# New orders of the parts, 992 fillers instead of 1418, 50 instead of 24 in front, and three small moves of work

### Which function is being tuned?

```python
h = tok(x, W, b)                       # 64 image tokens per element, width 64
h = concat([h, txt], axis=1)           # T = 96 tokens
h = h + ssm_stack(layernorm(h))        # 4 layers of a linear state space model over the 96 tokens
h = h + moe(layernorm(h))              # 16 experts, 2 chosen for each token
h = h + causal_attention(layernorm(h)) # 8 heads
h = h + lstm(layernorm(h))             # 96 steps in order, each needs the last hidden state
# one step of lstm: i, g, o from x_t @ U + h @ V + b;  c = h*c + i*g;  h = o*tanh(c)
```

### What does the change do?

All the tables are new, `T0` goes from 112 to 125 slots (the slots before it have no fixed length), and the fillers of `FILLS` from 1418 to 992: ahead of the first step from 487 to 235, in the steps from 931 to 757 (by chunk of 16 steps from 168, 122, 137, 121, 172, 211 to 109, 93, 87, 81, 165, 222). `FILL_FIRST` is 50 instead of 24. The memset of `WU`, ahead of the load of the expert weights, goes from GpSimd to the head of VectorE's program and covers partitions 64 to 127 alone; the two memsets of `XF1` move there from VectorE's part `fix`. The centring of the query, key and value weights, one GpSimd instruction over all three, becomes three parts `ce0`, `ce1`, `ce2`. The waits of TensorE ahead of the first `x1` move into that part. The table `DVE_MID`, which says what VectorE does between the scan of a step and its product, names other parts.

```diff
-SSM_START = (0, 32, 38, 44, 50, 56)
-START = (0, 79, 95, 111, 127, 143)
-T0 = 112
...
-AT_WEIGHTS = 23
...
-DVE_MID = ("h1", "ga", "ks", "mix1", "gs", "ga_", "kn", "r0", "mix3", "fn", "fa")
-FILL_FIRST, FILL_LOAD, FILL_POWER = 24, 4, 6
...
+SSM_START = (0, 33, 39, 45, 51, 57)
+START = (0, 91, 107, 123, 139, 155)
+T0 = 125
...
+AT_WEIGHTS = 38
...
+DVE_MID = ("ka", "m1", "r1", "la", "mix1", "fa", "ga_", "m0")
+FILL_FIRST, FILL_LOAD, FILL_POWER = 50, 4, 6
...
@@ -329,8 +331,6 @@
             pool.wait_ge(S("cst"), 3)
             ln_power(pool, "a", 0)
             pool.memset(UF[:, :, D:], 0.0).then_inc(S("pad"), 1)
-            pool.memset(WU[:, :], 0.0).then_inc(S("wu0"), 1)
-
             pool.memset(AB[:, 0, :, 0], 0.0).then_inc(S("ab"), 1)
             pool.memset(AB[:, 0, :, 1], 1.0).then_inc(S("ab"), 1)
             pool.memset(AB[:, 1, :, 1], 1.0).then_inc(S("ab"), 1)
@@ -348,11 +348,12 @@
                 pool.wait_ge(S("ld_lay"), 16)
                 pool.tensor_tensor(HO[:, :, :], H[:, :, :], WL[:, LAY["boutr"]].unsqueeze(1).to_broadcast([128, NC, D]), ALU.add).then_inc(S("ho"), 1)
 
+            def centred(a):
+                pool.wait_ge(S("ld_att"), 16)
+                pool.tensor_tensor(wqkv[:, a, :, 1:D], wqkv[:, a, :, 1:D], wqkv[:, a, :, 0:1].to_broadcast([D, NH, D - 1]), ALU.subtract).then_inc(S("wq1"), 1)
+
             def first_heads():
-                pool.wait_ge(S("ld_att"), 16)
-                pool.tensor_tensor(wqkv[:, :, :, 1:D], wqkv[:, :, :, 1:D],
-                                   wqkv[:, :, :, 0:1].to_broadcast([D, 3, NH, D - 1]), ALU.subtract).then_inc(S("wq1"), 1)
-                pool.wait_ge(S("wq1"), 1)
+                pool.wait_ge(S("wq1"), 3)
                 pool.tensor_copy(wqkv[:, :, :, 0], wqkv[:, :, :, D]).then_inc(S("wq"), 1)
 
             def gate_weights():
@@ -394,7 +395,9 @@
                 if g == AT_WEIGHTS + 2:
                     gate_weights()
                 for part, c in stages(POOL_FIRST, POOL_SSM, POOL_AT, g):
-                    if part == "heads":
+                    if part in ("ce0", "ce1", "ce2"):
+                        centred(int(part[2]))
+                    elif part == "heads":
                         first_heads()
                     elif part == "ho":
                         residual()
@@ -609,6 +612,10 @@
 
         @block.vector
         def _(dve):
+            dve.memset(WU[D:128, :], 0.0).then_inc(S("wu0"), 1)
+            dve.memset(XF1[D:128, :, :], 0.0).then_inc(S("xf0"), 1)
+            dve.wait_ge(S("xf0"), 1)
+            dve.memset(XF1[D:D + 1, :, :], 1.0).then_inc(S("one"), 1)
             dve.wait_ge(S("wtk"), 1)
             dve.wait_ge(S("ld_tok"), 16)
             dve.tensor_copy(wtok[:, :], PS[:, 0, 0:2]).then_inc(S("wtk_o"), 1)
@@ -675,9 +682,6 @@
                     ln_sums(dve, "a", c, H[:, c, :])
 
             def fixed():
-                dve.memset(XF1[D:128, :, :], 0.0).then_inc(S("xf0"), 1)
-                dve.wait_ge(S("xf0"), 1)
-                dve.memset(XF1[D:D + 1, :, :], 1.0).then_inc(S("one"), 1)
                 dve.wait_ge(S("ld_id"), 16)
                 dve.tensor_copy(identb[:, :], ident).then_inc(S("idb"), 1)
 
@@ -1076,6 +1080,11 @@
                 i.then_inc(S("aw"), 1)
 
             def turn_x1(c):
+                if c == 0:
+                    pe.wait_ge(S("idb"), 1)
+                    pe.wait_ge(S("one"), 1)
+                    pe.wait_ge(S("ld_up"), 16)
+                    pe.wait_ge(S("ld_b2"), 16)
                 pe.wait_ge(S("f_n"), c + 1)
                 take(2, ("x1_f", c + 1))
                 pe.transpose(PS[0:D, 2, 0:128], X1[:, c, :], ident).then_inc(S("x1_t"), 1)
@@ -1218,11 +1227,6 @@
                     gates(t)
                 if g == AT_WEIGHTS:
                     weights()
-                if g == PE_FIRST["x1"]:
-                    pe.wait_ge(S("idb"), 1)
-                    pe.wait_ge(S("one"), 1)
-                    pe.wait_ge(S("ld_up"), 16)
-                    pe.wait_ge(S("ld_b2"), 16)
                 if t > TC and t % TC == 2:
                     turn_out(t // TC - 1)
                 for n, (part, c) in enumerate(stages(PE_FIRST, PE_SSM, PE_AT, g)):
```

More of the change, by code:

```diff
@@ L49 @@
 ATT, ATT_W = columns((("wq", NH * (D + 1)), ("wk", NH * (D + 1)), ("wv", NH * (D + 1)), ("wu", NH * D)))
-SSM_START = (0, 32, 38, 44, 50, 56)
-START = (0, 79, 95, 111, 127, 143)
-T0 = 112
+SSM_START = (0, 33, 39, 45, 51, 57)
+START = (0, 91, 107, 123, 139, 155)
+T0 = 125
 END = T0 + T
-AT_WEIGHTS = 23
-PE_SSM = dict(t1=18, s0=0, d1=12, t2=28, d2=23, s2=20, t0=7, s3=30, t3=38, d0=3, d3=33, s1=10)
-ACT_SSM = dict(c0=8, g0=3, g3=31, c2=27, g2=23, c3=38, c1=17, g1=12)
-DVE_SSM = dict(n1=14, n2=24, n0=5, E1=10, E0=0, b0=7, b1=17, v2=24, v0=6, b2=26, v1=14, E3=30, n3=34, b3=36, E2=20, v3=34)
@@ L61 @@
[L61 to L78, removed]
@@ L79 @@
-POOL_FIRST = dict(pn1=102, gb=65, g=80, k=81, w3=28, ho=13, hb=76, f=61, w0=0, w1=13, h2=80, l=104, heads=13, in3=8, pn0=95, w2=17)
-DVE_MID = ("h1", "ga", "ks", "mix1", "gs", "ga_", "kn", "r0", "mix3", "fn", "fa")
-FILL_FIRST, FILL_LOAD, FILL_POWER = 24, 4, 6
-FILLS = ((0, 0, 0, 1, 1), (0,), (0,), (0, 3), (0,), (0,), (0, 10, 12), (0, 0), (0, 24, 9), (0, 0, 0, 0, 9, 11, 0), (0,), (0, 0), (0,), (0, 0), (0, 0,
[14 rows of a table removed]
+AT_WEIGHTS = 38
+PE_SSM = dict(s0=2, t2=30, s3=32, s1=11, s2=21, d2=24, d0=3, t3=41, t0=9, t1=20, d1=14, d3=34)
@@ new lines @@
+ACT_SSM = dict(c1=21, g1=15, g3=37, c3=44, g0=4, c2=32, g2=26, c0=11)
+DVE_SSM = dict(b1=18, E0=0, n3=34, E3=30, v3=34, E2=21, b2=27, n2=24, v0=5, v2=24, n0=4, E1=10, n1=15, b0=6, v1=15, b3=36)
+POOL_SSM = dict(y0=14, w2=37, y2=33, w0=15, w3=45, y3=43, w1=26, y1=23)
+PE_AT = dict(sc1=41, sc3=43, pt0=44, up4=25, up7=31, dn2=32, gt=27, pt2=45, up2=22, up6=30, x1=18, up5=25, up0=19, x3=49, sc0=40, pt1=44, x2=38,
+             dn0=26, pt3=45, up1=20, z0=44, db=31, ao=47, xt0=39, dn1=27, dn3=32, sc2=42, up3=22, lg=21, wo=2, z1=46, u0=39, u1=39, xt1=40)
@@ new lines @@
+ACT_AT = dict(x3=49, e2=43, x2=38, x1=18, z0=46, pt1=45, relu1=24, pt0=44, relu2=28, gt=28, xt0=41, xt1=41, e0=41, u0=39, relu3=31, e1=42, u1=39,
+              th=24, z1=46, relu0=21, e3=43)
+DVE_AT = dict(ka=37, kn=37, m1=43, h1=3, r1=44, r0=42, la=48, ln=48, fs=4, mix1=30, gs=34, h3=47, fa=7, y=31, mix2=32, mix3=32, ga=21, ga_=35, gn=35,
+              ls=47, fn=7, m0=41, ks=36, mix0=29)
+POOL_AT = dict(red0=39, k=43, red1=40, h2=42, hb=36, pn1=54, pn0=53, f=13, l=55, gb=31, g=41)
+PE_FIRST = dict(up4=68, d2=12, t2=23, lg=61, pt3=116, d3=30, z1=117, s1=6, kl=12, q0=23, in2=7, up1=60, u0=96, up0=56, u1=96, pt2=114, z0=114, dn2=78,
+                up6=76, up7=76, x3=124, in1=4, t3=42, s2=10, in3=12, dn0=68, x2=94, xt0=96, up2=65, s0=3, dn1=71, x1=53, d1=6, kp3=3, q1=24, sc0=96,
+                dn3=78, q3=44, in4=15, sc1=96, up5=72, sc2=109, t1=7, pt0=110, d0=3, sc3=109, db=78, ao=121, s3=29, xt1=107, wo=46, up3=66, gt=69,
+                kp4=4, pt1=113, kp5=4, t0=4, q2=31, kp6=11)
@@ new lines @@
+ACT_FIRST = dict(g0=4, kp4=4, pt0=113, th=64, relu0=61, u0=96, kp5=8, in2=15, z0=118, z1=118, c2=26, c0=4, xt0=105, g2=15, e0=98, c3=38, g1=8, x2=95,
+                 kp3=2, g3=37, e1=104, relu2=74, c1=9, relu1=68, relu3=78, in4=16, kl=15, e2=112, pt1=117, x3=123, gt=82, xt1=105, x1=51, u1=97,
+                 e3=112)
+DVE_FIRST = dict(kl=19, y1=12, n1=12, E3=28, n0=2, E1=10, h1=44, n3=32, y2=15, kp6=15, r0=103, v3=34, ga_=84, gs=80, ks=90, b1=13, ka=91, kn=91,
+                 y3=28, fn=49, E2=13, E0=0, kp3=1, v1=12, in5=35, in1=2, gn=87, ga=61, b0=8, h3=116, fs=46, in2=6, v0=6, ln=123, y=79, in3=6, in4=12,
+                 y0=0, b2=27, kp4=6, red=79, fix=39, ls=117, m1=104, la=120, m0=95, mix1=73, fa=47, r1=104, n2=15, mix2=76, mix0=72, mix3=77, kp5=10,
+                 b3=35, v2=15)
@@ L99, in stages @@
+POOL_FIRST = dict(heads=39, k=98, pn0=117, w2=33, g=96, in3=5, f=58, ce0=3, l=128, ho=26, h2=97, pn1=120, ce1=6, ce2=32, w3=44, hb=86, w1=22, gb=74,
+                  w0=3)
+DVE_MID = ("ka", "m1", "r1", "la", "mix1", "fa", "ga_", "m0")
+FILL_FIRST, FILL_LOAD, FILL_POWER = 50, 4, 6
+FILLS = ((0,), (0,), (0,), (0, 0, 0, 0), (0, 0, 0, 27, 3), (0,), (0, 1, 0), (0, 30, 0), (0,), (0,), (0, 5), (0, 0), (0, 0, 10, 0), (0,), (0,), (0, 0),
[14 rows of a table added]
 def stages(first, ssm, others, g):
```

### What did one profiled run look like?

The page is one execution under the profiler, slowest core; times in us unless marked ns, Lnnn a source line. Parts: engine busy times, 40 slices in busy tenths (PEclk is TensorE's granted clock), DMA queues, the critical chain, the costliest instruction groups (busy, mean ns, idle before and its releaser), DMA issues.

```text
span 313.2 us, 10734 instructions; the slowest of 8 cores (307.9 to 313.2 us)
## 1 busy us (share of the span) xinstructions
PE 287.1 (92%) x4403; PEld 243.1 (78%) x4403; DVE 135.1 (43%) x638; ACT 126.1 (40%) x505; POOL 84.8 (27%) x210
## 2 busy tenths in 40 slices
PE   8999788899997989899989998998899889989996
PEld 7888677777785878787878877887778778868774
DVE  1423442344446132435553155526552764453332
ACT  2100111221321433266544455467537754664342
POOL 2302422334525131711350124313331242020000
PEclk9999959999999999999996599999999999987999
DMA  6540000000000000000000000000000000000000
GB/s 142 145 148 0 3 2 2 4 3 3 2 2 3 2 0 4 0 2 3 3 2 6 0 3 2 7 2 3 3 4 4 0 3 7 2 2 2 7 2 4
DMA packets 2798, 4.25 MB, mean 14 GB/s; under 512 B 1085, under 2 KB 2365, under 8 KB 2621
## 3 DMA queue, kind: packets, MB, share of 16 engines
q1 hardware_dynamic: 2318, 3.17, 4.0%
q10 hardware_dynamic: 432, 0.39, 0.5%
HBM read 3.37 MB, written 0.20 MB: 11 GB/s over the span
## 4 chain that ended last, share of the span: by engine, by line
PE 68%; DVE 12%; ACT 8%; issue 6%; POOL 5%; DMA 1%; DVEq 0%; POOLq 0%; ACTq 0%
PE PS L902 15%; PE PS L1193 9%; PE PS L1093 9%; PE PS L1112 4%; DVE Cc L782 3%; PE PS L1147 3%; PE PS L1053 2%; PE PS L1171 2%; PE PS L1127 2%; ACT Tc L564 2%; PE PS L952 2%; PE PS L1033 2%; POOL stats L242 2%; ACT AB L560 2%; DVE HX L787 2%
## 5 line engine op out<-in xcount | busy, mean ns | idle before, releaser
L902 PE MATMUL PS<-busy 128*128 128x128 bf16 x1418 | 108.0, 226 | 3.6 <-DVE E L692 3.6
L902 PEld LDWEIGHTS PS<-busy 128*128 128x128 bf16 x1418 | 86.9, 102 | 9.8 <-DVE E L692 4.4
L1193 PEld LDWEIGHTS PS<-HX,WM 128*64 128x64 f32 x384 | 30.9, 142 | 21.1 <-DVE HX L787 13.1
L782 DVE TENSOR_TENSOR_SCAN Cc<-AB 64x24 f32<-64x24 f32 x96 | 20.0, 209 | 61.0 <-ACT AB L560 60.4
L1193 PE MATMUL PS<-HX,WM 128*64 128x8 f32 x384 | 39.4, 211 | 7.2 <-DVE HX L787 6.3
L242 POOL TENSOR_TENSOR stats<-stats,mhalf 128x1 f32<-128x1 f32 x43 | 23.7, 555 | 57.2 <-DVE stats L237 57.2
L560 ACT ACTIVATE AB<-PS 64x16 f32<-64x16 f32 x96 | 17.9, 187 | 44.2 <-PE PS L1193 43.0
L1093 PE MATMUL PS<-XF,WU 128*128 128x128 f32 x192 | 31.2, 303 | 0.9 <-ACT HR L503 0.5
L1195 PE MATMUL PS<-HX,WM 128*64 128x8 f32 x192 | 27.8, 217 | 0.0
L1093 PEld LDWEIGHTS PS<-XF,WU 128*128 128x128 f32 x192 | 25.6, 203 | 2.2 <-issue 1.6
L564 ACT ACTIVATE Tc<-Cc 64x8 f32<-64x8 f32 x96 | 20.4, 213 | 10.0 <-DVE Cc L782 3.9
(11 more groups left out here) (182 smaller groups left out, 428.6 us busy)
## 6 DMA issues: line engine op xcount, KB each, us to landing
WM<-moew SPq DMA_DIRECT2D x1, 882.5 KB, 8.0
WU<-upw SPq DMA_DIRECT2D x1, 524.1 KB
WA<-attw SPq DMA_DIRECT2D x1, 518.0 KB, 8.7
XR<-xf SPq DMA_DIRECT2D x1, 384.0 KB, 7.9
WL<-layw SPq DMA_DIRECT2D x1, 256.0 KB, 6.1
WS<-ssmw ACTq DMA_DIRECT2D x1, 192.0 KB, 4.0
out<-O SPq DMA_DIRECT2D x6, 32.0 KB, 1.5
XR<-xf SPq DMA_DIRECT2D x1, 128.0 KB, 4.3
```

What stands on the lines that cost most here:

```text
L782: dve.tensor_tensor_scan(Cc[:, :, :].rearrange("p b k -> p (b k)"), ab[0], ab[1], 0.0, ALU.mult, ALU.add).then_inc(S("cc"), 1)
L902: mm(PS[:, 3, 384:512], busy[:, :], busy[:, :], start=False, stop=True, skip_group_check=True)
L1193: i = mm(PS[0:D, 0, g * NB:(g + 1) * NB], W3[:, g, :], HX[:, t, :], start=True, stop=True)
```

### What were the times without the change?

| what | before |
|---|---|
| median of 3 runs | 317.64 us (316.22 to 317.98) |
| profiled execution, its own time | 315.0 us |
| span of its slowest core | 313.2 us |
| spans of its 8 cores | 307.9 to 313.2 us |
| granted TensorE clock of that core, mean | 0.956 of full |
| busy: TensorE / VectorE / ScalarE / GpSimd | 287.1 / 135.1 / 126.1 / 84.8 us |
| fillers of line 902, TensorE busy with them | 1418, 108.0 us |
| fillers ahead of the first step / in the 96 steps | 487 / 931 |
| first and last scan of the recurrence (96 of them) start at | 129.5 and 309.9 us |
| GpSimd memset of `WU` | from 10.09 us, 1.81 us |
| GpSimd centring of the attention weights, one piece | 2.7 us |
| line 910, the first 24 fillers | from 0.98 us, 2.74 us |

### Faster or slower?

The kernel now needs 14.6% less time.

| what | before | after |
|---|---|---|
| median of 10 runs | 317.4 us (315.6 to 321.4) | 270.65 us (269.2 to 271.7) |
| ratio, 95% interval | | 0.854 (0.851 to 0.857) |
| span of the profiled core | 313.2 us | 269.4 us |
| spans of the 8 cores | 307.9 to 313.2 us | 262.3 to 269.4 us |
| first scan of the recurrence starts at | 129.5 us | 101.1 us |

A forecast was written before the change was run, and what follows sets the result against it. It took TensorE's in-order queue, fillers included, as the bound: 317.6 - 7.7 (fillers) + 1.5 (front) - 1 (earlier loads, split centring) - 1.5 (new orders) = 309 us; predicted 309.0 us, range 300 to 319.

The forecast's parts named there:

- the new orders perhaps 1.5 us: Whole kernel: ordering the parts anew was credited with a gain of perhaps 1.5 us.
- the filler time in the chain of waits: Fillers' share of the chain: 15.0% of the first 129.5 us and 15.5% of the rest, 19.4 and 28.5 us.
- Half of the removed fillers comes back: Fillers removed before and in the steps (10.0 and 5.3 us): other engines' waits open, so half counts, 7.7 us.
- The strongest way to the other side is the clock: Rival: fewer fillers, more 1.2 GHz stretches, adding 14 us or so, about 322 us; chance of slower by over 0.5%: 0.21.
- 26 more fillers in front cost 1.5 us: At the start: 26 more fillers put 1.4 to 2.9 us in the way, counted as 1.5 us lost.
- Earlier loads and the centring in three pieces give about 1 us: Earlier expert-weight loads, and centring split so GpSimd's other work gets in between, give back about 1 us.
- Removed fillers in the steps: In the 96 steps: 174 of 931 fillers go, 5.3 us if the chain's filler time shrinks with their number.
- The 1.35 us of a bare step: Late steps: 1.35 us between hidden states, with 14 fillers free inside that wait; the average step takes 1.90 us.

The follow-up runs named there:

- the tables and the three pieces: Kernel before with all new tables (992 fillers) and centring in three pieces, memsets at old places: 283.6 us with 24 fillers in front, 269.9 us with 50.
- the tables alone: Kernel before with all new tables, 992 fillers and T0 = 125, but 24 fillers in front, memsets at old places, centring in one piece: 288.0 us.

### Why was the prediction wrong?

**Main cause.** The gain is that of the new orders: the small moves (50 fillers in front, early memsets, centring in three pieces) with the old orders and 1418 fillers took 313.8 us, and with the new orders and as many fillers 282.2 us, 31.6 us less. The old orders ran much of the state space layers of the later chunks by themselves, with waits and fillers between their parts; the new ones put the experts' and attention's matmuls of chunk 0 there, which so enters the experts at 50.1 us instead of 75.3 us. Of the 31.6 us about two thirds are this overlap: two cores of these kernels at a clock of 0.973 and 0.976 lie 21.5 us apart, 14.9 of it idle time of TensorE. The rest goes with the clock, 0.936 to 0.945 on the slowest cores with the old orders and 0.976 to 0.980 with the new. That the work then needs fewer fillers is a further 11.6 us (282.2 to 270.65 us with 1418 cut to 992). So the way is 316.5 us, 313.8 with the small moves, 282.2 with the orders, 270.65 with fewer fillers: 2.7, 31.6 and 11.6 us. The shares depend on the order in which the pieces are put in: the new orders and 992 fillers without the small moves bring 28.5 us (288.0 us), and the moves on top of them 17.4 us.

**The step that failed: "the new orders perhaps 1.5 us".** The forecast took the filler time in the chain of waits, 48 us, shrank it with the number of fillers, and left 1.5 us to the orders. They are worth 31.6 us. The forecast looked at how much of each stretch was filler, and not at what the new tables put side by side. The profile of before had the sign: ahead of the first step TensorE was busy 117.6 of 129.5 us, but 39.6 of that were fillers, so real work was only 78 us there, and the other 51 us were waits or their filling.

**"Half of the removed fillers comes back" (7.7 us).** As a rule for fillers by themselves it was wrong in both directions. With the old orders the cut from 1418 to 992 made the kernel 17 us slower (333.6 us; 8 us in the lowest of five runs), at a clock of 0.79 to 0.85; with the new orders the same cut made it 11.6 us faster. What a filler costs depends on what stands round it.

**"The strongest way to the other side is the clock" (322 us).** Right as a mechanism, and it is what happens when the fillers alone are cut: 324.8 to 336.6 us, 3 to 15 us beyond the price given (309 and the 14 us named for it would be 323). The whole change does not go that way, since real work bridges the waits: its slowest core shows the mean clock of before, 0.955 against 0.956. The clock still costs it time: without the early memsets a core at 1.000 ended in 257.7 us, 11.7 us before the slowest core of the kernel after, and 3.55 us of that is a pause told of below.

**"26 more fillers in front cost 1.5 us".** Wrong in sign. The first 24 did end before the first weights had landed, as the forecast says, by 0.45 us on the slowest core. The 26 more do hold TensorE for 2 us longer (its first real matmul starts at 6.29 instead of 4.17 us), but with the tables and the three pieces they took the kernel from 283.6 to 269.9 us. TensorE runs at half pace at the start. With 24 in front this lasted to about 26 us on some cores and not on others; with 50 the matmuls of all eight cores ran at full pace from 5.3 to 6.6 us on, until two of them fell to the lower clock at about 14.5 us. And with 24 seven of the 32 cores of four executions ran at a mean clock of 0.90 to 0.95 and took 274 to 283 us, at least one in each, where with 50 this befell one core of 32 (275.7 us); the slowest core sets the time. That the early full pace is what spares the cores the later fall is not shown: in the execution profiled with 24 in front four cores that started at half pace ran on at a mean clock of 0.993 to 1.000, and the one core with 50 that fell had started at full pace. The Trainium skill, "TensorE: Matmul & The Clock Gate", section "What's actually happening", says: "the default state is throttled, and activity releases the throttle." The traces agree with the first half, as every core read starts at half pace. With the second they agree in part: behind 50 fillers all eight cores came to full pace by 6.6 us, but with 24 in front a core stayed at half pace up to about 26 us although TensorE was busy for 9.80 of the 10 us from 10 to 20 us; its 27 fillers at 23 us took 3.06 us, and those of a core that had come to full pace early took 1.68 us.

**"Earlier loads and the centring in three pieces give about 1 us".** The centring was the larger part: in the kernel after, with one piece in place of three, 288.5 against 270.65 us, so 17.8 us. It is not the 2.7 us of the instruction. It keeps TensorE waiting for 1.7 us in one piece, on most cores the granted clock then falls to the lower level, and on the slowest two the next 41 and 51 us run at 1.2 GHz, at about 0.4 us lost for each (18.8 us between two cores of another run that differ by 48 us at the lower level). On five cores the stretch was 13.7 us, and one core with the same wait kept its clock. The early memsets gave nothing (269.9 without, 270.65 us with them): the loads that start 7 us earlier hold up TensorE for 3.55 us at 14.6 us (1.9 to 3.8 us on the other cores), and behind it the clock was 0.50 for 10.2 to 13.7 us on all eight cores; with the memsets at their old places that fall was seen on two of eight. Those two cores ended at 267.1 us, so the slowest core gains little when the pause is gone. No core of the kernel after was over 270 us in twelve executions, and without the early memsets one was (275.7 us); whether the early memsets have a part in that is not shown.

**Removed fillers in the steps.** The 1.35 us of a bare step were read rightly: the 13 to 16 fillers inside it are free, and the late steps still take 1.34 us; with 20 in it a step took 1.55 us. The 96 steps gained 15.3 us, of which 12.2 are filler time and 4.0 idle.

What stays open: why the same wait of 1.7 us lets the clock fall for 51 us on one core and not at all on another; how the tables' parts (which chunk starts when, which order in a slot) divide the 31.6 us, since all tables go together and no run mixes them; and the old orders with 992 fillers at full clock, as no core ran them so.

### What carries over to other kernels?

Fillers that show up in the chain of waits are a sign of missing overlap, not the cost itself: count the real work in the stretch, see whether work of another chunk could stand there, and only then take fillers away. Price the waits of the matmul engine by what the clock does behind them, and not by the instruction that makes them: here one instruction of 2.7 us on another engine cost 17.8 us. Where the slowest of many cores sets the time, compare the cores of one run: two that run one program 25 us apart, one of them at clock 1.00, show what the clock takes and what the schedule could do.

### What did the runs show of the hardware?

- The granted clock in the records says 1.00 up to its first recorded change, also where the matmuls ran at half pace: 27 fillers took 3.06 us at a recorded 1.00 on one core and 1.68 us on another. The pace of a known matmul is the better witness at the start. The Trainium skill, "TensorE: Matmul & The Clock Gate", section "Seeing it yourself", warns that these trace events were seen to be unreliable; this agrees.
- Once down, the clock stayed down while TensorE was busy all the time: 44.93 of 45 us busy at 0.50 with the tables alone. In the same execution another core of the same program had the same 1.7 us wait that the fall came behind, and kept 1.000 all along.
- With the loads of the expert weights started 7 us earlier TensorE paused for 3.55 us (1.9 to 3.8 us on the other cores) inside one group of 16 matmuls, with no wait in the program. The DMA share was 1.00 from 10 to 14 us, ahead of the pause, and 0.69 in it. With the later loads the longest pause was 0.85 us.
